# The left factors of column groups 1 and 3 of the state-space stage on GpSimd instead of VectorE

## The edit

The four products of groups 1 and 3 are made by GpSimd in an order of its own, with a semaphore of their own; those of groups 0 and 2 stay between VectorE's levels. VectorE still makes both sums of the last group, now one after the other behind its second level. TensorE waits for `lefts` or `lefts_odd` by the group.

```diff
--- before.py
+++ after.py
@@ -109,7 +109,7 @@
         exps, b_powers, g_made = sem("exps"), sem("b_powers"), sem("g_made")
         eighth, low_made, squared8, squared, level = sem("eighth"), sem("low_made"), sem("squared8"), sem("squared"), sem("level")
         dve_c = sem("dve_chain")
-        lefts, rights = sem("lefts"), sem("rights")
+        lefts, lefts_odd, left_sums, rights = sem("lefts"), sem("lefts_odd"), sem("left_sums"), sem("rights")
         summed, evac = sem("summed"), sem("evac")
         stored = [sem(f"k_stored{q}") for q in range(2)]
         block = ctx.enter_context(nc.Block())
@@ -121,6 +121,12 @@
         def channel(k, j):
 
             return (k // (NCHUNK // 2)) * P + j * 64 + (k % (NCHUNK // 2)) * HC
+
+        def left_factor(eng, g, r, x, o):
+
+            h = group(g)
+            return eng.tensor_tensor(l4[o][:, g % 2], c_in[:, r, h, :].unsqueeze(3).to_broadcast([P, GH, B, NA]),
+                                     x[:, h, :].unsqueeze(2).to_broadcast([P, GH, B, NA]), ALU.mult)
 
         def quarters(sp, tile, src, done):
 
@@ -313,18 +319,15 @@
                     V.tensor_tensor(pw_im[:, hq, odd], t[2], t[3], ALU.add).then_inc(done, 1)
 
             def left(g, part):
-
-                h = group(g)
-                c = [c_in[:, r, h, :].unsqueeze(3).to_broadcast([P, GH, B, NA]) for r in range(2)]
-                if g >= 2:
-                    dve.wait_ge(summed, 4 * (g - 1))
+                if g == 2:
+                    dve.wait_ge(summed, 4)
                 for r, x, o in ((0, g_re, 0), (1, gn_im, 1)) if part == 0 else ((0, gn_im, 2), (1, gn_re, 3)):
-                    V.tensor_tensor(l4[o][:, g % 2], c[r], x[:, h, :].unsqueeze(2).to_broadcast([P, GH, B, NA]), ALU.mult)\
-                        .then_inc(lefts, 1)
-                if g == GROUPS - 1:
-                    dve.wait_ge(lefts, 4 * g + 2 + 3 * part)
-                    o = 2 * part
-                    V.tensor_tensor(l4[o][:, g % 2], l4[o][:, g % 2], l4[o + 1][:, g % 2], ALU.add).then_inc(lefts, 1)
+                    left_factor(V, g, r, x, o).then_inc(lefts, 1)
+
+            def left_sum(g, part):
+                dve.wait_ge(lefts_odd, 4 * (g // 2) + 2 + 2 * part)
+                o = 2 * part
+                V.tensor_tensor(l4[o][:, g % 2], l4[o][:, g % 2], l4[o + 1][:, g % 2], ALU.add).then_inc(left_sums, 1)
 
             wait()
             dve.wait_ge(c_loaded, 64)
@@ -333,12 +336,17 @@
                 dve.wait_ge(level, 2 * (2 * g + 1))
                 if g == 0:
                     dve.wait_ge(g_made, 2)
-                left(g, 0)
+                if g % 2 == 0:
+                    left(g, 0)
                 right_level(g, 1, 1)
                 dve.wait_ge(level, 2 * (2 * g + 2))
                 if g == 0:
                     dve.wait_ge(g_made, 3)
-                left(g, 1)
+                if g % 2 == 0:
+                    left(g, 1)
+                if g == GROUPS - 1:
+                    left_sum(g, 0)
+                    left_sum(g, 1)
                 right_level(g, 2, 2)
                 dve.wait_ge(rights, 4 * (g + 1))
 
@@ -351,6 +359,13 @@
             pool.wait_ge(ident_made, 1)
             nc.gpsimd.affine_select(out=ident[:], in_=ident[:], compare_op=ALU.not_equal, fill=1.0, base=0,
                                     pattern=[[-1, P]], channel_multiplier=1).then_inc(ident_made, 1)
+            pool.wait_ge(c_loaded, 64)
+            pool.wait_ge(g_made, 3)
+            for g in range(1, GROUPS, 2):
+                if g >= 2:
+                    pool.wait_ge(summed, 4 * (g - 1))
+                for r, x, o in ((0, g_re, 0), (1, gn_im, 1), (0, gn_im, 2), (1, gn_re, 3)):
+                    left_factor(nc.gpsimd, g, r, x, o).then_inc(lefts_odd, 1)
 
         @block.tensor
         def _(pe):
@@ -370,8 +385,12 @@
 
             pe.wait_ge(ones_made, 2)
             for k in range(NCHUNK):
-                if k % 2 == 0:
-                    pe.wait_ge(lefts, 2 * k + 4 + (2 if k == NCHUNK - 2 else 0))
+                if k % 4 == 0:
+                    pe.wait_ge(lefts, k + 4)
+                if k % 4 == 2:
+                    pe.wait_ge(lefts_odd, k + 2)
+                if k == NCHUNK - 2:
+                    pe.wait_ge(left_sums, 2)
                 pe.wait_ge(rights, 2 * (k + 1))
                 if k >= 4:
                     pe.wait_ge(evac, 2 * (k - 3))
```

## The program it belongs to

```python
dtA = A * dt[:, None]                       # (256 channels, 64 states), complex
dA = (1.0 + dtA / 2) / (1.0 - dtA / 2)
C_term = C * B[None]                        # C: (8, 256, 64), complex
V = jnp.exp(jnp.log(dA)[:, :, None] * jnp.arange(256))
K = 2.0 * jnp.einsum('chn,hnl->chl', C_term, V).real
...
h = jnp.concatenate([K, txt], axis=1)       # then attention and experts
```

## Baseline

| | before |
|---|---|
| median of 3 runs | 650.47 us (650.17 to 650.52) |
| the profiled execution | 649.62 us, its span 647.9 us |
| busy over the span | PE 491.7, DVE 447.5, ACT 283.1, POOL 119.5 us |
| PE, state-space stage (38 to 96 us) | 28.87 us busy of 58 |
| last copy out of PSUM in the stage | begins at 94.55 us |
| next phase's first work on VectorE | 101.86 us, after 14.44 us idle |

### Its profile

The page is one execution under the profiler, slowest core; times in us unless marked ns, Lnnn a source line. Parts: engine busy times, 40 slices in busy tenths (PEclk is TensorE's granted clock), DMA queues, the critical chain, the costliest instruction groups (busy, mean ns, idle before and its releaser), DMA issues. The chain is left out here.

```text
span 647.9 us, 11681 instructions
## 1 busy us (share of the span) xinstructions
PE 491.7 (76%) x4596; PEld 466.1 (72%) x4596; DVE 447.5 (69%) x1141; ACT 283.1 (44%) x487; POOL 119.5 (18%) x125
## 2 busy tenths in 40 slices
PE   0035542369999999999844679399999999997894
PEld 0024432369999999999744679399999999897894
DVE  5999935647988977977575775156566656467885
ACT  1512113536887876878553541033434444331110
POOL 1000001000000000000045687100000000047773
PEclk9985555579999999999885779699999999999999
DMA  5951126223101201100011322641776652235444
GB/s 153 416 214 36 37 65 160 32 92 79 25 2 25 24 2 25 26 2 0 2 45 53 131 82 98 151 109 31 171 170 170 157 147 67 62 102 148 144 121 134
DMA packets 44042, 60.09 MB, mean 93 GB/s; under 512 B 13144, under 2 KB 37849, under 8 KB 43736
## 3 DMA queue, kind: packets, MB, share of 16 engines
q1 hardware_dynamic: 35112, 43.59, 23.7%
q0 software_dynamic: 7808, 15.67, 9.9%
q10 hardware_dynamic: 1072, 0.15, 0.1%
HBM read 32.19 MB, written 27.26 MB: 92 GB/s over the span
## 5 line engine op out<-in xcount | busy, mean ns | idle before, releaser
L1421 ACT ACTIVATE silu_g<-psGU 128x384 f32<-128x384 f32 (+1 forms) x64 | 33.9, 531 | 115.4 <-PE psGU L1491 115.4
L366 PE MATMUL psK<-pw_re,l 64*32 64x64 f32 x896 | 26.3, 307 | 61.1 <-DVE pw_im L313 38.6
L1136 POOL DMA_INDIRECT expert_rows<-ring,slot_in x48 | 54.2, 1129 | 85.7 <-DVEq L713 63.1
L366 PEld LDWEIGHTS psK<-pw_re,l 64*32 64x32 f32 x896 | 18.0, 139 | 63.8 <-issue 63.6
L1304 DVE TENSOR_TENSOR act_a<-silu_g,psGU 128x384 f32<-128x384 f32 (+1 forms) x64 | 38.5, 602 | 36.2 <-ACT silu_g L1421 36.0
L1489 PE MATMUL psGU<-job_x_hi,sh_w 128*128 128x384 f32 x128 | 47.4, 371 | 13.9 <-DVE act_a L1304 11.4
L1284 POOL DMA_INDIRECT ring<-expert_out,slot_out x24 | 25.2, 1051 | 173.1 <-DMA expert_out<-y_out 166.1
L1489 PE MATMUL psGU<-job_x_hi,ex_w 128*128 128x480 f32 x128 | 49.9, 390 | 0.0
L886 PE MATMUL psF<-h_hi,w 128*128 128x384 f32 x128 | 45.2, 353 | 4.9 <-DVE w L588 4.6
L1491 PE MATMUL psGU<-job_x_hi,ex_w 128*128 128x480 f32 x128 | 48.9, 382 | 0.0
L886 PE MATMUL psG<-sh_w,w 128*128 128x384 f32 x128 | 45.9, 359 | 3.7 <-DVE sh_w L593 3.7
(11 more groups left out here) (223 smaller groups left out, 1490.7 us busy)
## 6 DMA issues: line engine op xcount, KB each, us to landing
expert_rows<-H SPq DMA_DIRECT2D x10, 768.0 KB, 17.8
xin<-expert_rows SPq DMA_DIRECT2D x8, 960.0 KB, 11.4
expert_out<-y_out SPq DMA_DIRECT2D x16, 480.0 KB, 3.9
raw<-in_ex_w SPq DMA_DIRECT2D x8, 768.0 KB, 7.4
H<-in_ln_bias POOLq DMA_DIRECT2D x8, 384.0 KB, 7.4
out<-H SPq DMA_DIRECT2D x8, 384.0 KB, 3.0
raw<-in_raw_w SPq DMA_DIRECT2D x1, 2304.0 KB, 10.4
ssm_kernel<-k_out SPq DMA_DIRECT2D x16, 128.0 KB, 2.3
```

The costliest lines, as they stand in the source:

```text
L366: mm = pe.matmul(psK[32 * j:32 * j + 32, half, k % 4, g * NB:(g + 1) * NB], l4[o][r, slot, col].rearrange("p c a -> p (c a)"), (pw_re, pw_ ...
L1136: G.indirect_dma_start(out=xs[:, :], out_offset=bass.IndirectOffsetOnAxis(ap=slot_in[:, k, b * TB + t:b * TB + t + 1], axis=0), in_=z_stag ...
L1421: A.activation(silu_g[par][:, 0:w], psGU[:, 2 * par, 0:w], ACT.Silu).then_inc(silu_ready, 1)
```

## Measured

Run time went up by 0.83%.

With the products on GpSimd the kernel takes 655.69 us (655.2 to 655.81, 4 runs) against 650.32 us (649.52 to 650.52, 4 runs) in the same comparison: 1.0083 times as long, 95% interval 1.0066 to 1.0101. The span of the profiled execution is 653.5 us, of the one before 647.9.

The account below looks back on a forecast made before the run. The prediction took TensorE to end last where the change acts, with VectorE's savings nearly all slack. Its terms, -0.5 + 2.7 + 0.5, summed to +2.7 us, for a forecast of 653.2 us, 80% range 649.6 to 658.5.

Parts of the forecast that it names:

- TensorE ends last, so the 9.2 us taken from VectorE are worth 0.5 us: Stage of the change: eight products leaving VectorE free 9.2 us, nearly all slack, so the gain is 0.5 us.
- VectorE loses up to 9.6 us beside the first products; I take 5: First four GpSimd products, beside VectorE's first group: VectorE loses 9.6 us if engines take turns, nothing if not; 5 taken.
- TensorE's long pause before its second burst hides 2.3 us of that loss: Before TensorE's second burst: the 4.24 us pause instead of 1.97 hides some 2.3 us of VectorE's early loss, leaving +2.7 us.
- The last four products: even, or +0.5: Last group: GpSimd's products start at 69.6, powers end at 83.8 against 85.4 us; even, or +0.5 us with some disturbance.
- The estimate of 2.4 us a product on GpSimd: GpSimd's product time, estimated from its memset for two reads and a write: about 2.4 us each, 9.6 us for four.
- -0.5 + 2.7 + 0.5: Whole kernel: VectorE's freed time -0.5, first four products after the pause +2.7, last four +0.5; sum +2.7 us.
- both costs: GpSimd's first four products beside VectorE's first group, +2.7 us after the pause, and its last four, even or +0.5 us.

## Review

### Why the direction was right and the terms were not

**The main cause.** While GpSimd makes a product of 2.0 us, VectorE's operation stands still for 1.6 to 1.75 us of it; all that VectorE ran in those stretches take two inputs from SBUF, the on-chip memory. Beside the first four products, four operations of VectorE lose 6.9 us together (the first chunk's powers end at 45.27 instead of 38.41 us), beside the last four another 6.7 (1.62 + 1.75 + 1.59 + 1.75): 13.6 us lost to save eight products of 1.15 us, 9.2 us. That the products themselves do it is shown by the run in which GpSimd filled the same tiles with constants at the same places and read nothing: VectorE's operations kept their lengths, and the kernel took 0.9954 times as long as before (645.69 us, interval 0.9929 to 0.9978) where the changed kernel took 1.0083 times (655.69 us). Fills neither read nor multiply. With GpSimd multiplying one input by a constant, VectorE was held for 0.7 to 0.9 us at the beginning of each operation and not for its 3.0 us, so the reading and not the multiplying is the likely part; no run separates the two altogether.

**The whole sum on VectorE.** There is a third loss. The products used to fill the time in which ScalarE makes the squares for the next level of powers; without them VectorE waits three times, 0.89, 1.34 and 0.89 us (before 50.10, 54.38 and 84.12), 3.1 us in all. 6.9 + 6.7 + 3.1 - 9.2 = 7.5 us; the powers of the last pair of chunks ended 92.71 - 85.41 = 7.3 us later. TensorE stood waiting for them, 3.53 us, and the last copy out of PSUM began at 101.24 instead of 94.55 us, 6.7 later. With group 1 alone on GpSimd that copy came 4.2 us later, with group 3 alone 2.5: the parts add up.

**"TensorE ends last, so the 9.2 us taken from VectorE are worth 0.5 us": wrong.** This was the main step that failed. It rested on one trace, in which TensorE had a pause of 4.24 us before its second burst. A second trace of the same kernel had 1.09 us there; TensorE then waited 1.66 us for VectorE at the third chunk and again at the last pair, and the last copy still began at 94.20 us. The two engines are level in that stage: in the second trace VectorE set the end, in the first TensorE reached the last pair just as VectorE was done with it. With the eight products left out on both engines the copy began at 90.24 us, so the freed time was worth 4.3 us of the stage (4.0 against the second trace), and 3.6 us of the kernel by the medians (645.91 for 649.5, ratio 0.996, interval 0.9929 to 0.9991).

**"VectorE loses up to 9.6 us beside the first products; I take 5": the mechanism right, the size too small.** 6.9 us were lost. Turn-taking was nearly complete: products of 2.0 us, start to start, cost 1.6 to 1.75 us each. The Trainium skill's page SBUF — State Buffer, section "Who interferes with whom", calls the ports that the two engines share an exclusive lock, and says that a VectorE instruction with two SBUF inputs contends with a GpSimd instruction that reads SBUF, not with one that only writes it. The products and the fills of this case agree with that; with GpSimd operations of one input the loss was 0.7 to 0.9 us of 3.0, so nothing was locked for the whole instruction, and there the measurement decides.

**"TensorE's long pause before its second burst hides 2.3 us of that loss": wrong.** The pause after the late start was 1.36 us, and in the second trace of before it was 1.09, so it isn't there to be counted on. And with group 1 alone on GpSimd TensorE waited 1.26 us for VectorE at the last pair: VectorE's lateness set the end, and nothing of its loss was hidden.

**"The last four products: even, or +0.5": too small.** The estimate of 2.4 us a product on GpSimd was too high (2.0 measured), so the four took 7.9 us (74.35 to 82.27) and not 9.6. They also began at 74.35 us and not at 69.6, since the chunk whose tiles they overwrite was summed later. But the estimate priced only GpSimd's own chain. The 6.7 us that VectorE lost in its first level of that group was left out, and with group 3 alone on GpSimd the kernel took 652.11 us, 1.0056 times before (1.003 to 1.0082).

**The sum.** -0.5 + 2.7 + 0.5 gave 2.7 us; 5.4 were measured, inside the range of 649.6 to 658.5. The direction held, though the gain and both costs were all read too small. That the time still fell inside is in part luck, as the errors ran against each other: by the stage's end the gain was 4.3 us and not 0.5, and the costs were 6.7 + 4.3 = 11.0 us and not 3.2. Of the stage's 6.7 us, 1.3 are missing from the kernel's 5.4. The first batch of the next phase is 6.7 us late (its x_hi at 115.92 for 109.25), the experts' last gathered input 5.5 (554.33 for 548.82). Two traces of the unchanged kernel differ by 0.4 us at the last copy and by 1.6 in the span (647.9, 649.5), so the runs can't say whether those 1.3 us were given back or are chance.

### What to carry to other kernels

Before work moves from VectorE to GpSimd, price it twice: what VectorE saves, and what VectorE's operations with two inputs in SBUF lose while GpSimd reads. Here a product moved saved VectorE 1.15 us and cost it 1.7 us, and it did not pay beside a busy VectorE; fills, which only write, cost nothing. And when two engines are level, one trace doesn't say which bounds the stage: look at a second execution, or leave the work out and see what comes free.

### What the runs showed of the hardware

- A GpSimd product of 1,024 f32 elements took 2.0 us start to start, and VectorE's took 1.15; a GpSimd operation with one input and a constant took longer, 3.0 us in the mean, for the same elements. It held VectorE for 0.7 to 0.9 us at its beginning and not for the rest.
- A stretched VectorE operation is blocked whatever its size: 1.96 us for 0.34, 2.19 for 0.44, 2.97 for 1.22. Short operations pay as much as long ones, since the loss belongs to the product they meet.
- TensorE worked in this stage in bursts of 128 matmuls with 1.1 to 2.6 us of pause between them, and 4.24 us once. The granted clock made little difference to their pace: it was 0.50 from 50 to 80 us in the first trace of before (1.2 GHz) and 1.00 in the second (2.4 GHz), and seven bursts with their pauses took 84.73 - 57.55 = 27.2 us in the one and 83.76 - 57.19 = 26.6 us in the other. The Trainium skill's page Runtime: NRT & Kernel Launch, section "Instruction fetch mechanics", says that instructions are fetched in blocks of 16 KiB, 256 instructions, and that the cost of crossing a block is mostly hidden. The 128 matmuls with their 128 weight loads are that number, and the instruction queue's packets here have 0.02 MB. The pauses of 1.1 to 2.6 us, though, aren't hidden; that they come from this fetching fits the numbers and wasn't tried. DMA by queue, 42 to 44 us, of the first trace of before, with the text rows' load on q1:

```profile
q1 hardware_dynamic: 530, 0.53, 78.0%
q8 instruction: 1, 0.02, 3.0%
```

and 40 to 42 us in the second:

```profile
q1 hardware_dynamic: 254, 0.26, 50.0%
q8 instruction: 1, 0.02, 3.0%
```

In narrower windows the packet of the first trace falls between 43.50 and 43.75 us, when the load is nearly over, and the pause was 4.24 us. In the second it falls between 40.50 and 40.75, before the load is in full, and the pause was 1.09. That the load held the packet up fits both. With group 3 alone it fell in the midst of the load (41.25 to 41.50), and the pause was 1.91. A run without the load wasn't tried.
